# Gated delta-rule attention and routed experts on eight cores: own task lists for the first and last rounds, and identity transposes in TensorE's waits

## The chip, the cores and the metric

The kernel runs on the eight NeuronCores of one Trainium2 chip, each with TensorE (PE), VectorE (DVE), ScalarE (ACT), GpSimd (POOL) and SyncE (SP), which here only issues DMAs. The metric is device time in microseconds: that of the slowest core, lower is better. TensorE's granted clock has two levels here, 2.4 GHz (1.00 in the profile) and 1.2 GHz (0.50).

## The reference

One layer on `x` of 4 sequences x 1024 tokens x 256: attention by a gated delta rule, then experts, each with a residual and a layer norm behind it. Cut to what matters:

```python
mixed = silu(causal_conv4(x @ W_qkv))            # 16 key heads, 32 value heads, 128 wide
q, k = l2norm(q) * 128**-0.5, l2norm(k); beta = sigmoid(x @ W_b)
g = -exp(A_log) * softplus(x @ W_a + dt_bias)
for t in range(1024):                            # state S: 128 x 128 for each value head
    S = S * exp(g[t])
    delta = (v[t] - k[t] @ S) * beta[t]
    S = S + outer(k[t], delta);  o[t] = q[t] @ S
gated = o * silu(x @ W_z)
x = layernorm(x + (rmsnorm(gated) * norm_w) @ W_out)
for e in range(8):                               # top 2 of 8 experts, weights cw
    out += cw[:, e] * ((silu(x @ w0[e]) * (x @ w1[e])) @ wo[e])
x = layernorm(x + out)
```

## The kernel before

Two cores share a sequence. Each has 512 own rows and 512 rows ahead of them (`PRE`, zeros on the first core of a pair), which it computes only to bring the state to where its own rows begin. All eight cores run the same program in three phases, with a barrier behind each.

**Preparation** (`build_prepare`) loads and transposes x (L402), splits it into a rounded part and a rest, multiplies it with the small b and a weights (L411), computes the decays (VectorE L455 to L474, ScalarE's exponentials and logarithm, L418 for running sums), and loads and splits the first head's projection weights (ScalarE L386 copies the rounded part, GpSimd L352 subtracts the rest). GpSimd makes the constants first, the identity `ident` foremost.

**Attention** (`build_attention`) works on 32 groups, a head's 512 rows of either kind; group number g = 2 * head + kind. A task name is a letter, what it does and a part; behind a slash stands the group, or a place. `A_` tasks project, convolve, normalise and transpose q, k and the two values (`A_p`, `A_s`, `A_t`, `A_n`, `A_b`) and project the gate (`A_z`). `D_` and GpSimd's `S_` make decays. `B_` tasks build the inverse of a triangular matrix for each of eight units: `B_kk` multiplies keys (VectorE scales the product, GpSimd's `B_kk` and `B_round` set its diagonal and pairs), `B_t2` transposes, then six levels `B_q0`, `B_x0` ... `B_q5`, `B_x5` alternate between TensorE and VectorE or ScalarE. `L_` (kind PRE) and `F_` (kind OWN) carry the state through chunks of 128 rows, one behind the other: `ks` state product, `w0`, `bw`, `cw`, `sw` state update, with VectorE or ScalarE between any two. `O_` tasks make outputs, gate, normalise and project them (`O_qm`, `O_gt`, `O_out`). `W_` tasks split the next head's weights.

Each engine has its own list of tasks (`ORDER`), which it issues strictly in order; semaphores link the lists. A list is run once for each of 19 rounds, with a lag per task; in rounds 0 to 2 and 15 to 18 the same list is run and the tasks that do not exist there are left out. A middle round handles two groups. TensorE's banks are handed round in the order of its list (`bank_table`).

**Experts** (`build_moe`): layer norm, transposes (L512), router logits (L1606), then eight experts with hidden products (L1582) in four blocks and output products (L1593). Weights are split by ScalarE (`split`, L1626 and L1629) and GpSimd, always for two experts ahead. In the code before, `split(e + 2)` follows `hidden(e)` on ScalarE.

The places that the change touches:

## Time and profile before

| what | us |
|---|---|
| median of 3 runs (1167.45 to 1170.52) | 1169.38 |
| the profiled execution | 1168.81 |
| its span on core 6, the slowest | 1167.1 |
| spans of the eight cores | 1159.9 to 1167.1 |
| preparation, to the first projection | 0 to 34.64 |
| attention, rounds 0 to 2 | 34.64 to 173.94 |
| rounds 3 to 14 | 173.94 to 843.28 |
| rounds 15 to 18 | 843.28 to 1008.49 |
| experts | 1008.49 to 1167.1 |

The boundaries between rounds are the starts of the first task of each round in TensorE's list, found by matching TensorE's matmuls to the list one by one. An engine's busy time counts its instructions; the idle time before an instruction is put down to whatever released it last.

### The profile page before, as it was taken

The numbers are of one execution on the slowest core, as the hardware profiler recorded it, in microseconds if no ns is written. First come the engines' busy times: TensorE is split into PE (matmuls) and PEld (weight loads), VectorE is DVE, ScalarE is ACT, GpSimd is POOL, SyncE is SP. The second block draws the span as 40 slices with busy tenths as digits, with TensorE's granted clock in tenths as the row PEclk, the third lists the DMA queues.
The fourth block names the chain that finished last, engine by engine and source line by source line (L and its number), as shares of the span: only waits on it lengthen the run. The fifth ranks groups of instructions, "written<-read, shape, count | busy, mean of one in ns | idle before, by whom it ended". The sixth has DMA issues, their size and how long they took to land. (4 is left out here: it accounts for less than half of the span.)

```text
span 1167.1 us, 29416 instructions; the slowest of 8 cores (1159.9 to 1167.1 us)
## 1 busy us (share of the span) xinstructions
PE 1078.5 (92%) x10292; PEld 952.8 (82%) x10292; DVE 876.5 (75%) x1944; ACT 883.2 (76%) x2373; POOL 635.5 (54%) x697
## 2 busy tenths in 40 slices
PE   3678899999999999999999999999999877599998
PEld 3456788989898989888898989898989765478887
DVE  3658788898989898989888988888898743344445
ACT  3478898989898989899998999898988733244431
POOL 3243556565656555566656565656565422467762
PEclk9889999999999999999999999999999997689999
DMA  2100000000000100000101000000000020223300
GB/s 71 46 14 6 20 2 20 20 20 20 23 26 19 25 15 25 15 24 15 24 16 29 12 27 20 20 20 19 21 2 20 11 64 1 69 95 109 108 1 19
DMA packets 38559, 33.06 MB, mean 28 GB/s; under 512 B 5264, under 2 KB 34192, under 8 KB 38416
## 3 DMA queue, kind: packets, MB, share of 16 engines
q1 hardware_dynamic: 37440, 31.08, 9.5%
q8 instruction: 87, 1.43, 0.5%
q14 instruction: 56, 0.46, 0.1%
q10 hardware_dynamic: 976, 0.10, 0.1%
HBM read 30.65 MB, written 0.52 MB: 27 GB/s over the span
## 5 line engine op out<-in xcount | busy, mean ns | idle before, releaser
L1203 DVE SCALAR_TENSOR_TENSOR at_conv<-bank,conv_w,at_conv 128x511 f32<-128x511 f32 x336 | 250.1, 744 | 11.4 <-ACT at_conv L995 5.4
L752 PE MATMUL bank<-x_s,w_s 128*128 128x512 f32 (+1 forms) x768 | 198.8, 393 | 4.0 <-DVE at_conv L1203 2.2
L752 PEld LDWEIGHTS bank<-x_s,w_s 128*128 128x128 f32 x768 | 133.7, 193 | 26.6 <-issue 3.5
L1403 POOL TENSOR_SCALAR_AFFINE_SELECT at_spread<-tab_g 128x1024 fp32r<-128x1024 f32 x64 | 76.2, 1190 | 79.6 <-PE bank L803 74.3
L1265 DVE TENSOR_TENSOR at_x_l<-bank,level_mask 128x512 f16<-128x512 f32 x128 | 88.0, 688 | 34.8 <-PE bank L842 33.7
L886 PE MATMUL bank<-at_resid_r,at_inv_t 128*128 128x128 f32 x512 | 106.4, 293 | 5.2 <-DVE at_resid_r L1294 2.7
L1418 POOL TENSOR_SCALAR_AFFINE_SELECT at_b_t<-at_b_t 128x1024 f32<-128x1024 f32 x32 | 41.2, 1287 | 125.5 <-DVE at_b_t L1238 125.5
L1442 POOL TENSOR_TENSOR at_k_dec<-at_k_tok,at_last_decay 128x256 f32<-128x256 f32 x112 | 68.6, 613 | 69.6 <-PE bank L886 69.6
L1088 ACT ACTIVATE at_inv<-bank 128x512 f16<-128x512 f32 x160 | 97.7, 610 | 10.0 <-PE bank L860 7.5
L1093 ACT ACTIVATE at_inv_h<-bank 128x512 f16<-128x512 f32 x160 | 97.7, 611 | 0.0
L995 ACT ACTIVATE at_conv<-bank,conv_w 128x512 f32<-128x512 f32 x112 | 79.6, 710 | 22.8 <-PE bank L752 17.6
L886 PEld LDWEIGHTS bank<-at_resid_r,at_inv_t 128*128 128x128 f32 x512 | 82.2, 191 | 14.8 <-DVE at_resid_r L1294 6.8
L842 PEld LDWEIGHTS bank<-at_inv,at_b_h 128*128 128x128 f16 x1536 | 62.9, 98 | 32.4 <-issue 15.3
L842 PE MATMUL bank<-at_inv,at_b_h 128*128 128x64 f16 x1536 | 78.3, 194 | 9.6 <-ACT at_inv L1079 6.2
L886 PE MATMUL bank<-at_w_val,at_b_t 128*128 128x128 f32 x512 | 82.4, 289 | 3.6 <-ACT at_w_val L1123 1.8
L854 PE MATMUL bank<-at_inv_h,at_x_l 128*128 128x64 f16 x1536 | 78.3, 194 | 5.7 <-DVE at_x_l L1265 3.9
L1303 DVE TENSOR_TENSOR at_w_val<-at_w_val,bank 128x256 f32<-128x256 f32 x128 | 53.5, 418 | 38.2 <-PE bank L886 35.4
L1582 PE MATMUL bank<-moe_xT,moe_w_s 128*128 128x512 f32 x336 | 79.3, 395 | 2.1 <-DVE moe_h_f L1681 2.1
L886 PE MATMUL bank<-at_w_val,at_k_dec 128*128 128x128 f32 x448 | 75.9, 292 | 3.9 <-DVE at_w_val L1303 1.2
L1008 ACT ACTIVATE at_silu<-at_conv 128x512 f32<-128x512 f32 x112 | 72.4, 646 | 7.9 <-DVE at_conv L1203 7.5
L1426 POOL TENSOR_TENSOR at_inv_h<-at_b_t,pair_mask 128x1024 f16<-128x1024 f32 x32 | 76.1, 2379 | 2.7
L854 PEld LDWEIGHTS bank<-at_inv_h,at_x_l 128*128 128x128 f16 x1536 | 60.1, 98 | 21.1 <-issue 8.1
(192 smaller groups left out, 3061.6 us busy)
## 6 DMA issues: line engine op xcount, KB each, us to landing
w_raw<-in_w_proj SPq DMA_DIRECT2D x60, 128.0 KB, 2.7
moe_w_raw<-in_w SPq DMA_DIRECT2D x14, 512.0 KB, 5.7
at_w_o<-in_w_out SPq DMA_DIRECT2D x16, 256.0 KB, 2.7
w_raw<-in_w_proj SPq DMA_DIRECT2D x15, 256.0 KB, 3.1
moe_wo_raw<-in_wo SPq DMA_DIRECT2D x7, 512.0 KB, 8.4
w_raw_first<-in_w SPq DMA_DIRECT2D x2, 512.0 KB, 7.6
w_raw<-in_w_proj SPq DMA_DIRECT2D x1, 768.0 KB, 4.6
pre_x_pre<-in_x SPq DMA_DIRECT2D x1, 512.0 KB, 4.2
```

The source lines that it names most:

```text
L752: last = mm(a_bank(name, g)[:, 0:cols.stop - cols.start], w_s[:, a, kt, w_cols(j)], x_s[:, b, kt, cols], start=(n == 0), stop=(n == KT * 3 ...
L842: last = mm(bank_b[0][:, u * P // 2:(u + 1) * P // 2], b_h[:, g % 2, u, :], even_blocks(inv[:, g % 2, u, :], s), start=True, stop=True)
L854: last = mm(bank_b[1][:, u * P // 2:(u + 1) * P // 2], x_l[l][:, u, :], odd_blocks(inv_h[:, g % 2, u, :], s), start=True, stop=True)
L886: last = mm(c_bank(name, on)[:, h * P:(h + 1) * P], lhs_of(on, h), rhs[:, on.kind, h, :], start=True, stop=True)
L995: last = copy(conv[:, j % 2], bank[:], ACT.Copy, scale=conv_w[:, g // KINDS, tap:tap + 1])
L1088: copy(even_blocks(inv[:, g % 2], s), bank_b[0][:].rearrange(shaped, u=UNITS, s=s), ACT.Copy).then_inc(inv_ready[l].sem, 1)
L1093: copy(odd_blocks(new, s), bank_b[1][:].rearrange(shaped, u=UNITS, s=s), ACT.Copy).then_inc(inv_t_ready[l].sem, 1)
L1203: tap = nc.vector.scalar_tensor_tensor(rows, ahead, weight, rows, ALU.mult, ALU.add)
L1265: nc.vector.tensor_tensor(even_blocks(x_l[l][:], s), bank_b[0][:].rearrange("p (u k s) -> p u k s", u=UNITS, s=s), mask.to_broadcast([P, U ...
L1403: nc.gpsimd.affine_select(out=spread[:].rearrange("p q u i -> p (q u) i"), in_=parts_of.unsqueeze(2).to_broadcast([P, 2 * HALF, P]), compa ...
L1426: nc.gpsimd.tensor_tensor(inv_h[:, g % 2], b_t[:, g % SLOTS], consts["pair_mask"][:].unsqueeze(1).to_broadcast([P, UNITS, P]), ALU.mult).t ...
L1582: last = mm(psum[2 * (m % 2) + w][:], w_of(e, a, w, kt)[:, m * P:(m + 1) * P], xT[:, x, kt, :], start=(n == 0), stop=(n == 3 * KT - 1))
```

## The change

Rounds 0 to 2 and 15 to 18 get lists of their own for every engine, `FIRST` and `LAST`, with the same tasks as before in another order; in `FIRST` the number behind the slash is the place s (the group for A, B and D), in `LAST` it counts from 32. `CLOCK_FILL` puts so many transposes of the identity ahead of a task on TensorE, into the bank that the task writes next (196 in all). TensorE transposes the identity also in the preparation (36, two times 9, 40, 25 and 5) and in the experts (20 and 10). In the preparation SP issues the first weights when the first half of x is in, no longer behind the small loads, and waits for the convolution weights; ScalarE rounds the weights ahead of the b/a sums and not behind the logarithm; GpSimd's subtraction is cut into four. In the experts ScalarE's `split` becomes `split_w` and `split_wo`; those of expert 2 move to behind the routing exponential and behind the second tanh of expert 1.

```diff
-ROUNDS = HK + 2 + max(lag for order in ORDER.values() for _, _, lag in order)
+REGULAR = range(3, HK - 1)
+FIRST = {
+    "tensor": places("""
+        A_p0/0 A_p1/0 A_p2/0 D_0/0 A_t0/0 A_p3/0 D_1/0 A_b0/0 B_kk/0 A_p0/1 A_t2/0 B_t2/0 A_p1/1 B_q0/0 B_x0/0 B_q1/0
+        A_t0/1 A_t3/0 B_x1/0 D_0/1 B_q2/0 B_x2/0 A_p2/1 B_q3/0 A_t1/1 D_1/1 A_p3/1 B_x3/0 A_b0/1 B_q4/0 A_p0/2 B_x4/0
+        B_kk/1 B_q5/0 A_t2/1 B_x5/0 A_b1/1 L_w00/2 L_bw0/2 A_p2/2 L_cw0/2 B_t2/1 L_sw0/2 A_t0/2 B_q0/1 L_ks1/2 B_qk/1
+        A_p3/2 L_w01/2 B_x0/1 D_0/2 L_bw1/2 B_q1/1 A_t3/1 L_cw1/2 B_x1/1 D_1/2 B_q2/1 L_sw1/2 A_b0/2 B_x2/1 A_p0/3
+        B_q3/1 L_ks0/3 A_p1/2 B_x3/1 A_t2/2 L_w00/3 B_q4/1 B_kk/2 L_bw0/3 A_t3/2 B_x4/1 A_p1/3 L_cw0/3 D_0/3 L_sw0/3
+        B_q5/1 A_t0/3 L_ks1/3 B_t2/2 A_p2/3 B_x5/1 B_q0/2 A_p3/3 B_x0/2 L_w01/3 A_b0/3 B_q1/2 B_x1/2 D_1/3 B_q2/2
...
+        B_x2/2 A_t1/3 L_bw1/3 B_q3/2 B_kk/3 B_x3/2 L_cw1/3 B_q4/2 L_sw1/3 A_t2/3 B_x4/2 F_ks0/4 B_q5/2 A_p0/4 B_x5/2
...
+    "vector": places("""
+        A_p0/0 A_s0/0 A_p2/0 A_n0/0 A_s2/0 B_kk/0 A_p3/0 A_p0/1 B_q0/0 A_s3/0 A_s0/1 B_q1/0 A_p1/1 B_q2/0 A_n0/1
...
+LAST = {
+    "tensor": places("""
...
+        L_ks1/0 B_q0/-1 L_w01/0 B_x0/-1 L_bw1/0 O_gt/-1 B_q1/-1 F_sw0/0 L_cw1/0 B_x1/-1 F_ks1/0 O_qm0/0 A_z/0 L_sw1/0
+        A_t3/-1 F_w01/0 B_q2/-1 L_ks0/1 F_bw1/0 A_z/1 L_w00/1 F_cw1/0 L_bw0/1 F_sw1/0 B_x2/-1 L_cw0/1 F_ks0/1 B_q3/-1
+        O_qm1/0 O_out/-1 B_x3/-1 L_sw0/1 F_w00/1 B_q4/-1 F_bw0/1 L_ks1/1 B_qk/-1 F_cw0/1 L_w01/1 F_sw0/1 B_x4/-1
+        L_bw1/1 F_ks1/1 B_q5/-1 L_cw1/1 A_t2/-1 O_gt/0 O_qm0/1 B_x5/-1 F_w01/1 F_bw1/1 L_sw1/1 F_cw1/1 F_ks0/2 O_qm1/1
+        O_out/0 F_w00/2 A_z/2 F_bw0/2 F_cw0/2 F_sw0/2 O_gt/1 F_ks1/2 O_qm0/2 F_w01/2 A_z/3 F_bw1/2 F_cw1/2 F_sw1/2
+        O_qm1/2 F_ks0/3 O_out/1 F_w00/3 F_bw0/3 F_cw0/3 F_sw0/3 F_ks1/3 O_gt/2 O_qm0/3 F_w01/3 F_bw1/3 F_cw1/3 O_qm1/3
+        O_out/2 O_gt/3 O_out/3
...
+CLOCK_FILL = {key: int(count) for key, count in (place.split(":") for place in """
+    A_t0/0:22 A_b0/0:8 B_kk/0:5 A_t2/0:12 B_t2/0:5 B_x0/0:5 B_q1/0:4 B_x2/0:6 B_x5/0:5 L_w00/2:3 L_bw0/2:4
+    L_sw1/2:5 L_w00/32:3 L_cw0/32:4 L_bw0/33:2 F_bw0/33:3 L_w01/33:3 F_bw1/33:5 F_cw0/34:4 F_sw0/34:4
+    O_gt/33:3 O_qm0/34:3 F_cw1/34:4 F_sw1/34:4 O_out/33:5 F_bw0/35:5 F_cw0/35:4 F_sw0/35:4 F_ks1/35:5
+    O_qm0/35:3 F_bw1/35:6 F_cw1/35:4 O_qm1/35:4 O_gt/35:25 O_out/35:5
+""".split())}
 A_BANK_USES = [f"A_{n}" for n in "p0 p1 p2 p3 t0 t1 t2 t3 b0 b1 z".split()]
...
-def run_pipeline(engine, mine):
-
-    for r in range(ROUNDS):
+def sequence(engine):
+
+    for name, s in FIRST[engine]:
+        yield name, subject(name, s), s
+    for r in REGULAR:
         for name, which, lag in ORDER[engine]:
-            on = subject(name, 2 * (r - lag) + which)
+            s = 2 * (r - lag) + which
+            on = subject(name, s)
             if on is not None:
-                mine[name](on)
+                yield name, on, s
+    for name, s in LAST[engine]:
+        yield name, subject(name, 2 * HK + s), 2 * HK + s
+
+
+def run_pipeline(engine, mine, ahead=None):
+
+    for name, on, s in sequence(engine):
+        if ahead is not None:
+            ahead(name, on, CLOCK_FILL.get(f"{name}/{s}", 0))
+        mine[name](on)
 
 
...
-            sp.wait_ge(small_in, 80)
+            sp.wait_ge(x_in[0], 16)
             sp.dma_start(w_raw[:], d["w_proj"][0]).then_inc(w_loaded, 16)
-            sp.dma_start(conv_w[:], d["conv_w"].rearrange("k p t -> p k t")).then_inc(w_loaded, 16)
+            sp.dma_start(conv_w[:], d["conv_w"].rearrange("k p t -> p k t")).then_inc(conv_in, 16)
+            sp.wait_ge(conv_in, 16)
 
...
-            nc.gpsimd.tensor_tensor(w_s[:, 1], w_raw[:], w_s[:, 0].bitcast(F32), ALU.subtract)
+            for kt in range(KT):
+                for cols in (slice(0, 3 * P), slice(3 * P, 6 * P)):
+                    nc.gpsimd.tensor_tensor(w_s[:, 1, kt, cols], w_raw[:, kt, cols], w_s[:, 0, kt, cols].bitcast(F32),
+                                            ALU.subtract)
...
+            act.wait_ge(w_loaded, 16)
+            copy(w_s[:, 0], w_raw[:], ACT.Copy).then_inc(w_hi, 1)
...
-            act.wait_ge(w_loaded, 32)
-            copy(w_s[:, 0], w_raw[:], ACT.Copy).then_inc(w_hi, 1)
...
+            def keep_clock(times):
+                for _ in range(times):
+                    nc.tensor.transpose(psum[6][:, 0:P], consts["ident"][:], consts["ident"][:])
...
+            keep_clock(36)
...
+                keep_clock(9)
...
+            keep_clock(40)
+            pe.wait_ge(exp_done, 2)
+            keep_clock(25)
...
+            pe.wait_ge(decay_exp, 2)
+            keep_clock(5)
...
-            run_pipeline("tensor", mine)
+            def keep_clock(name, on, times):
+
+                if not times:
+                    return
+                if name in A_BANK_USES:
+                    wait_a_bank(name, on)
+                    bank = a_bank(name, on)
+                elif name in FRONT_BANK_USES:
+                    wait_front_bank(name, on)
+                    bank = front
+                elif name in C_BANK_USES:
+                    wait_c_bank(name, on)
+                    bank = c_bank(name, on)
+                else:
+                    bank = psum[7]
+                for _ in range(times):
+                    nc.tensor.transpose(bank[:, 0:P], ident[:], ident[:])
+
+            run_pipeline("tensor", mine, keep_clock)
...
+            keep_clock(20)
             transpose_rows(pe, nc, psum, acc, rows_ln, consts["ident"][:], range(2, CH)).then_inc(t_done, KT)
+            keep_clock(10)
...
+                    if e == 1 and m == 1:
+                        split_wo(2)
...
+                        split_w(2)
...
-            split(0)
+            split_wo(0)
             for kt in range(KT):
                 act.wait_ge(t_done, kt + 1)
                 copy(xT[:, 0, kt, :], psum[kt][:], ACT.Copy).then_inc(t_hi, 1)
-            split(1)
+            split_w(1)
+            split_wo(1)
             for e in range(NEXP):
                 hidden(e)
-                if e + 2 < NEXP:
-                    split(e + 2)
+                if 1 <= e < NEXP - 2:
+                    split_w(e + 2)
+                    split_wo(e + 2)
```

## Rows read from the trace of the kernel before

**Rows 1.** Windows, core 6: busy time (instructions) of each engine, granted clock, DMA.
```profile
core 6: us, PE busy (x) PEld busy (x) DVE busy (x) ACT busy (x) POOL busy (x), PEclk, DMA share, GB/s
34.64:173.94 139.30, 114.52 (x1147) 95.40 (x1148) 104.21 (x212) 106.19 (x285) 59.78 (x68) 0.93 0.08 18
396.97:452.70 55.73, 55.52 (x595) 49.96 (x592) 49.02 (x110) 50.53 (x143) 33.06 (x39) 1.00 0.08 21
899.21:954.24 55.03, 47.84 (x486) 41.10 (x482) 35.21 (x88) 36.05 (x96) 20.68 (x27) 1.00 0.15 40
954.24:994.43 40.19, 27.86 (x121) 22.39 (x119) 12.44 (x34) 10.28 (x33) 9.47 (x11) 0.75 0.00 0
994.43:1008.49 14.06, 9.35 (x28) 7.16 (x29) 5.08 (x10) 4.43 (x14) 9.17 (x9) 0.64 0.00 0
```

**Rows 2.** Timeline of the preparation, core 6: start, duration, instruction, [idle before <-releaser].
```profile
10.08 0.31 ACT L366 ACTIVATE pre_w_ba_s<-pre_w_ba 128x128 fp32r<-128x128 f32 x1 [5.38 <-DMA pre_norm<-in_norm_w]
...
12.43 7.01 PE L411 MATMUL bank<-pre_w_ba_s,x_s 128*128 128x128 f32 x32 [2.18 <-DVE x_s L441]
...
25.69 3.63 POOL L352 TENSOR_TENSOR w_s<-w_raw,w_s 128x1536 fp32r<-128x1536 f32 x1 [17.41 <-ACT w_s L386]
...
26.12 3.49 DVE L463 SCALAR_TENSOR_TENSOR pre_beta_all<-pre_ba,pre_ln_big 128x256 f32<-128x256 f32 x1
...
29.64 0.42 DVE L464 SCALAR_TENSOR_TENSOR pre_g_all<-pre_ba,pre_ln_big 128x256 f32<-128x256 f32 x1
...
30.80 1.22 PE L418 MATMUL bank<-pre_g_all,upto 128*128 128x256 f32 x2 [11.35 <-DVE pre_g_all L466]
```

**Rows 3.** Timeline of TensorE in the preparation on core 4.
```profile
7.50 1.94 PE L402 MATMUL bank<-ident,pre_x_pre 128*128 128x128 f32 x8 [7.50 <-POOL level_mask L314]
...
9.24 1.92 PE L402 MATMUL bank<-ident,acc 128*128 128x128 f32 x8
...
11.70 3.96 PE L411 MATMUL bank<-pre_w_ba_s,x_s 128*128 128x128 f32 x32 [0.54 <-DVE x_s L441]
```

**Rows 4.** Windows of core 4, the stretch behind L411.
```profile
15.00:18.40 3.40, 0.66 (x4) 0.52 (x3) 0.84 (x2) 1.73 (x4) 0.00 (x0) 0.51 0.00 0
```

**Rows 5.** The page's DMA issues: count, size, median us to landing.
```profile
w_raw<-in_w_proj SPq DMA_DIRECT2D x1, 768.0 KB, 4.6
```

**Rows 6.** Timeline of core 6 in the first two rounds of attention.
```profile
52.64 1.06 PE L812 MATMUL bank<-at_kT 128*128 128x128 f32 x8
...
55.60 1.22 DVE L1238 TENSOR_TENSOR at_b_t<-bank,at_decay 128x1024 f32<-128x1024 f32 x1
...
62.71 0.58 PE L842 MATMUL bank<-at_inv,at_b_h 128*128 128x64 f16 x8 [1.21 <-ACT at_inv L1079]
...
80.53 0.41 PE L854 MATMUL bank<-at_inv_h,at_x_l 128*128 128x64 f16 x8 [1.19 <-ACT at_x_l L1108]
...
89.05 0.40 PE L842 MATMUL bank<-at_inv,at_b_h 128*128 128x64 f16 x8 [1.21 <-ACT at_inv L1079]
```

**Rows 7.** Timeline of core 6 at the end of attention.
```profile
986.59 0.61 PE L886 MATMUL bank<-at_w_val,at_k_dec 128*128 128x128 f32 x4
...
987.89 0.70 PE L875 MATMUL bank<-at_state,at_kT 128*128 128x256 f32 x2 [0.70 <-DVE at_state L1321]
...
994.43 1.00 PE L911 MATMUL bank<-at_state,at_qT 128*128 128x256 f32 x2 [0.71 <-DVE at_w_val L1303]
...
1002.88 1.12 PE L923 MATMUL bank<-ident,at_o_tok 128*128 128x128 f32 x4 [3.93 <-POOL at_o_tok L1457]
...
1004.77 3.71 PE L932 MATMUL bank<-at_w_o,at_o_T 128*128 128x256 f32 x8 [0.78 <-ACT at_o_T L1158]
```

**Rows 8.** Timeline of core 6 at the start of the experts.
```profile
1017.05 8.08 PE L1582 MATMUL bank<-moe_xT,x_s 128*128 128x512 f32 x24 [2.01 <-DVE moe_xT L1701]
...
1034.79 5.60 PE L1582 MATMUL bank<-moe_xT,moe_w_s 128*128 128x512 f32 x24
...
1037.61 1.90 ACT L1626 ACTIVATE moe_w_s<-moe_w_raw 128x2048 fp32r<-128x2048 f32 x1
...
1042.52 7.28 PE L1582 MATMUL bank<-moe_xT,moe_w_s 128*128 128x512 f32 x24 [2.12 <-DVE moe_h_f L1681]
```

More of the change, by code:

```diff
@@ L61, in parts, with places @@
     return [(part[:-2], int(part[-1]), int(lag)) for part, lag in (slot.split(":") for slot in order.split())]
+def places(order):
+    return [(place.split("/")[0], int(place.split("/")[1])) for place in order.split()]
 ORDER = {
@@ L170, in bank_table @@
     table, order = {}, []
-    for r in range(ROUNDS):
-        for name, which, lag in ORDER["tensor"]:
-            if name in uses:
-                on = subject(name, 2 * (r - lag) + which)
-                if on is not None and not (name in ("L_ks0", "L_ks1") and on.c == 0):
-                    before = order[-banks] if len(order) >= banks else None
-                    table[use_key(name, on)] = (len(order) % banks, before)
-                    order.append((name, on))
+    for name, on, _ in sequence("tensor"):
+        if name in uses and not (name in ("L_ks0", "L_ks1") and on.c == 0):
+            before = order[-banks] if len(order) >= banks else None
+            table[use_key(name, on)] = (len(order) % banks, before)
+            order.append((name, on))
     return table
@@ L259, in build_prepare @@
         small_in = sem("small_in")
-        w_loaded, w_hi = sem("w_loaded"), sem("w_hi")
+        w_loaded, w_hi, conv_in = sem("w_loaded"), sem("w_hi"), sem("conv_in")
         xT_done, xT_hi, xT_lo = sem("xT_done"), sem("xT_hi"), sem("xT_lo")
@@ L1598, in output, with keep_clock @@
                     last.then_inc(o_done, 1)
+            def keep_clock(times):
+                for _ in range(times):
+                    nc.tensor.transpose(psum[7][:, 0:P], consts["ident"][:], consts["ident"][:])
+            keep_clock(20)
             transpose_rows(pe, nc, psum, acc, rows_ln, consts["ident"][:], range(2, CH)).then_inc(t_done, KT)
+            keep_clock(10)
             pe.wait_ge(t_lo, KT)
@@ L1618, in _, with split_w, split_wo @@
             copy = nc.scalar.activation
-            def split(e):
-                raw_w, raw_wo, w_in_e, wo_in_e, count = raw(e)
-                if e:
-                    act.wait_ge(w_in_e, count * 32)
-                    wait(act, h_done[MT - 1], e - W_SLOTS + 1)
-                    copy(w_s[:, e % W_SLOTS, 0], raw_w, ACT.Copy).then_inc(w_hi, 1)
+            def split_w(e):
+                raw_w, _, w_in_e, _, count = raw(e)
+                act.wait_ge(w_in_e, count * 32)
+                wait(act, h_done[MT - 1], e - W_SLOTS + 1)
+                copy(w_s[:, e % W_SLOTS, 0], raw_w, ACT.Copy).then_inc(w_hi, 1)
+            def split_wo(e):
+                _, raw_wo, _, wo_in_e, count = raw(e)
                 act.wait_ge(wo_in_e, count * 16)
```

81 lines of the change are left out of this document (added).

## The prediction

> **What bounds the kernel now.** I read the windows by stage first. They split the profiled execution into preparation (0 to 34.64 us), attention rounds 0 to 2 (to 173.94), twelve like rounds (to 843.28), rounds 15 to 18 (to 1008.49) and the experts. In a middle round TensorE is busy 55.52 of 55.73 us [rows 1]: it sets the pace there, and the change leaves those rounds alone. Its matter is the ends. In the first three rounds TensorE is busy 114.52 of 139.30 us at a mean granted clock of 0.93; of rounds 15 to 18 the part up to 954.24 has 47.84 of 55.03, the next 40.19 us have 27.86 at 0.75, and the last 14.06 have 9.35 at 0.64 [rows 1]. The chip grants 1.2 or 2.4 GHz, so 0.75 means half the time at the lower level. These stretches wait on chains that run from engine to engine, and then compute slowly because TensorE had idled.
>
> Then the timeline. One trap: the page prints clock 1.00 for the preparation, but the trace has no clock record from that time, and the durations say otherwise. L411's 32 matmuls take 7.01 us on core 6 [rows 2] and 3.96 on core 4, which had run 16 transposes back to back just before (7.50, 9.24) [rows 3]. So core 6 prepares at 1.2 GHz.
>
> **The sum** is made against the profiled execution: 1168.81 us, span 1167.1, 0.6 under the median of 1169.38.
>
> *Price of a filler.* Eight transposes at half clock take 1.94 us [rows 3]: 0.24 us each; at full clock half, 0.12. There are 124 in the preparation, 84 in rounds 0 to 2, 112 in rounds 15 to 18, 30 in the experts. A filler costs nothing inside a wait and its whole length in front of ready work: from 0 to 42 us for all 350 at full clock. I take them as hidden where the task behind them waited before, and name the exceptions.
>
> *Do they hold the clock?* On core 4 the only work of TensorE since the start is those 16 transposes, and L411 right behind them runs at full rate [rows 3]; the clock then fell behind L411, at 0.51 in the next stretch [rows 4]. So transposes raise it here. The Trainium skill says the opposite (TensorE: Matmul & The Clock Gate, Part 4: PE-mode transpose): the full clock does not engage for transposes, since they do not count as work in the same way. By that rule the sum would be the rival "no clock" below; core 4 speaks against it, and I go by core 4.
>
> *Preparation, -4.* L411 at full clock: -3.0 (7.01 to 3.96). The weight split of GpSimd (L352, 3.63 us) has run under L463, which takes 3.49 us on VectorE where L464, same form, needs 0.42 [rows 2]; ScalarE's copy and the split now move ahead of the b/a products, GpSimd's part in four pieces: -3.1. Against that: the first 36 fillers, 4.3 to 8.6 us long, start when the identity is made, soon after the start, and may hold up the transposes of x by 1 us; but ScalarE reads those only behind the small loads and its first copy, from 10.4 on [rows 2]: 0 to +1, I take 0. ScalarE's weight copy now stands ahead of its copies of the b/a sums and waits for weights that land 4.6 us after their issue [rows 5], so near 10 to 12, before the first sums are done: 0. SP now issues the 768 KB of weights when the first x is in, so they compete with the small loads that release ScalarE at 10.08 [rows 2]: 0 to +3, I take +1. The 65 fillers behind L411 need 7.8 us at full clock, 15.6 at half, and the wait there shrinks from 11.35 [rows 2] to 8.3: 0 to +7; clock falls behind L411 on core 4, but 40 transposes should raise it again: +0.7. The five behind the last exponential stand before the barrier: +0.6. SP's new wait for the convolution weights ends long before that barrier: 0. Sum -3.8, taken as -4; bounds -7 and +3.
>
> *Rounds 0 to 2, -12.5.* The task sets per round stay; only their order changes. (a) Up to the first level product at 62.71 the chain is serial. Key products end at 53.70, yet VectorE multiplies them at 55.60 [rows 6]: the convolutions A_p3/0 and A_p0/1, which stood ahead of B_kk/0 in its list, now stand behind. On TensorE, A_p0/1 and A_t2/0 no longer stand ahead of B_kk/0, and D_0/0 goes ahead of A_t0/0, which lets GpSimd's spread pass the key norm. I take -6: 1.9 for VectorE, 4 for the rest, which on the chain can lie between 0 and 7. (b) From the last level of group 0 (80.53) to the first of group 1 (89.05) pass 8.52 us [rows 6], because B_kk/1, the multiply, two GpSimd passes and B_t2/1 run after that level. Now B_kk/1 stands ahead of B_q5/0: -3 (bounds 0 and -8). (c) B_t2/2 goes ahead of B_x5/1 and B_kk/3 ahead of B_x3/2: two more hand-overs, but TensorE is nearly full there: -2 (0 to -5). (d) 0.07 of 139.3 us missing clock is 9.8 us; most of that lies in (a) and under waits, so -1.5. Sum -12.5. Floor: 114.5 less 9.8 is 105 of pure work, and the first chain leaves TensorE idle 11 us at best, so at most about -22; at least -4.
>
> *Rounds 15 to 18, -17.* Up to 954.24 TensorE waits 7.2 of 55.03 us [rows 1]; three chains run side by side (states of heads 14 and 15, last inverse), and the new list puts A_z/32 and A_z/33 earlier and the last inverse's levels later, so the states go first: -4 (0 to -7). From 954.24 to 994.43 head 15's last four chunks run one behind the other, 10.0 us each. The last chunk at full clock took 6.54 us from its state product (987.89) to its outputs (994.43); the state update that the other three add is 1.30 (986.59 to 987.89) [rows 7]. Four and three of these make 30.1: -10. The tasks that fill its gaps (O_out of 33, A_z of 34 and 35) are longer than the waits of 0.7 us that they stand in [rows 7], and five fillers (0.6) about fill one; so not under 26, and with the clock gained alone 37: -14 to -3. The tail: 25 fillers (3.0 us) fit the 3.93 us wait ahead of the last O_gt, and O_out then takes half of its 3.71 [rows 7]; O_qm1 and O_gt give the rest of -3 (0 to -3.5).
>
> *Experts, -6.3.* Fillers warm the clock under the layer norm, so the first 24 hidden products take 5.60 instead of 8.08: -2.5. ScalarE split expert 2 (from 1037.61 on) between hidden(0) and hidden(1), so tanh of expert 1 came late and TensorE waited 2.12 us for h_f at 1042.52, after which it ran 24 products in 7.28 instead of 5.60 [rows 8]. Now split_w(2) lies in the routing wait and split_wo(2) behind the second tanh: -2.1 and -1.7. GpSimd's order is unchanged; it is next late: its low part of expert 1's first block follows split_wo(2), but TensorE needs what hangs on it only after output(0). Bounds -1 and -8.
>
> Together -4 -12.5 -17 -6.3 = -39.8: **1129 us**.
>
> **Rivals.**
> - *The chains keep the pace.* Reordering wins only the low ends: -4 in front, 0 -3 -3 behind, and -4 -6.3 stay: 1149. For it: positions in TensorE's list move by a few us of work only, and ScalarE (50.5 of 55.7) and VectorE (49.0) are nearly as full [rows 1]. Against it: the hand-overs named above are waits on order, not on length.
> - *Near the floors.* -22 in front, -7 -14 -3.5 behind, -10 elsewhere: 1112. Against it: every engine issues in order, and three are nearly full in between.
> - *No clock.* Transposes leave the clock where it is. Then the 65 fillers behind L411 take 15.6 us in a wait of 8.3 (+7.3), L411 keeps its 7.0, and with -3.1, +1.2 and +1 the preparation loses 6.4; in front -11 for the order and +5 for fillers at half clock; behind -4 -4, and +2 since 25 fillers take 6.0 us; experts -2.1: -7.7, 1161. This is what the rule of the Trainium skill named above would do; core 4's rows are against it.
> - *Slower: fillers in front of ready work.* In rounds 0 to 2 and 15 to 18, 196 fillers at 0.12 are 23.5 us on TensorE, which issues in order. If the new lists leave no waits where the fillers stand, all of it lands on the path. That decides when the lists themselves save under 23.5 -10.3 = 13 us; if they save none, 1182. For it: five fillers are 0.6 us, against waits of 0.7 [rows 7]. Against it: the chain of head 15 must wait five times a chunk for other engines, whatever the order.
>
> **How the numbers follow.** Forecast 0.60 (its own range 1117 to 1142), chains 0.15, floors 0.12, no clock 0.07, slower 0.06. The range 1107 to 1152 leaves out the last two (0.13), a third of the chains case and a few parts of the floors case: 0.20. A measurement of this kernel tells 0.3%, 3.5 us, from no change. Faster by more: 0.60 +0.15 +0.12 and 0.05 of the no-clock case, 0.92; within: 0.02; slower: 0.06.
>
> **What would show it.** Preparation: L411 near 4 us, L463 near 0.5, first L752 near 30.6 instead of 34.64; if small loads end later than 11, the new weight load was the price. Front: first L842 near 55, round 3 (first L911 of chunk pair 5, now 173.94) about 16.5 earlier. Behind: state products of the last chunks 7 to 8 us apart, granted clock near 1.0 from 954 on. Experts: no 2 us wait in front of the third block of expert 1. I am wrong if the middle rounds change length, if transposes run at 0.24 us throughout, or if the fillers are followed by tasks whose data were long ready.

## The result and the profile after

The changed kernel takes 1143.48 us against 1169.5 for the kernel before: ratio 0.9777, 95% interval 0.9762 to 0.9792. Times and ratios here and below leave out the executions in which one die ran clearly longer at a lower clock. That is 26.0 us less, where 39.8 were forecast. It lies inside the range of 1107 to 1152, but 1.5 us above the forecast's own range (1117 to 1142), towards the rival in which the chains keep the pace (1149). The profiled execution has a span of 1141.6 us on its slowest core, now core 5; the eight lie between 1136.2 and 1141.6.

The windows of core 5 over the stages of [rows 1], in the same columns; the second is a middle round.

```profile
core 5: us, PE busy (x) PEld busy (x) DVE busy (x) ACT busy (x) POOL busy (x), PEclk, DMA share, GB/s
35.42:164.47 129.05, 118.22 (x1232) 99.58 (x1233) 108.02 (x212) 104.49 (x285) 60.62 (x71) 0.99 0.07 20
387.77:443.50 55.73, 55.52 (x591) 49.95 (x591) 49.04 (x110) 50.51 (x143) 32.98 (x39) 1.00 0.08 21
836.12:894.52 58.40, 55.51 (x583) 49.17 (x582) 50.69 (x110) 48.78 (x137) 31.96 (x37) 1.00 0.04 11
894.52:945.24 50.72, 47.41 (x498) 42.45 (x494) 34.49 (x85) 35.49 (x92) 21.02 (x26) 1.00 0.14 43
945.24:976.89 31.65, 27.99 (x187) 23.21 (x187) 13.03 (x36) 9.11 (x32) 8.24 (x10) 1.00 0.00 1
976.89:987.78 10.89, 8.77 (x57) 7.49 (x57) 5.44 (x11) 4.44 (x14) 7.01 (x8) 1.00 0.01 2
```

The middle round has not changed. In the last two stretches the granted clock is 1.00, where it was 0.75 and 0.64. But attention starts at 35.42, no earlier than before (34.64). TensorE's busy time counts the fillers too.

The stages of all kernels below, in us, medians of the eight cores of the profiled execution (boundaries found as in [rows 1]): preparation; rounds 0 to 2; on to the round-15 task O_qm0/29; on to F_ks0/34, where head 15's last four chunks begin; these, to O_qm1/35; the tail; the experts. The last column is the range over the cores at which the small loads release ScalarE.

| kernel | prep. (range) | 0-2 | to 29 | to 34 | last chain | tail | experts | release |
|---|---|---|---|---|---|---|---|---|
| before | 34.98 (30.86-35.72) | 138.25 | 669.37 | 110.98 | 36.64 | 13.93 | 157.74 | 9.3-11.2 |
| changed | 32.59 (29.66-35.42) | 128.95 | 671.58 | 109.12 | 31.64 | 10.89 | 153.09 | 10.7-14.0 |
| no_fillers | 34.92 (32.58-35.95) | 131.02 | 671.32 | 109.58 | 31.19 | 14.41 | 154.70 | 11.0-14.4 |
| old_lists_fillers | 33.62 (29.27-36.12) | 137.29 | 669.50 | 112.30 | 37.87 | 10.88 | 152.83 | 11.1-14.8 |
| tail_from_16 | 32.35 (29.65-35.90) | 128.89 | 669.57 | 110.47 | 31.64 | 10.88 | 152.83 | 11.0-14.6 |
| double_fillers | 34.94 (30.53-35.41) | 133.98 | 671.42 | 110.81 | 35.09 | 11.54 | 152.40 | 10.8-14.3 |
| small_loads_first | 31.10 (29.78-32.40) | 128.92 | 671.48 | 109.09 | 31.65 | 10.89 | 153.82 | 10.6-11.9 |
| conv_late | 34.02 (29.13-35.61) | 128.96 | 671.49 | 109.12 | 31.64 | 11.64 | 153.06 | 11.0-14.2 |
| hold_clock_early | 32.05 (31.36-33.53) | 128.94 | 671.38 | 109.02 | 31.64 | 11.68 | 153.06 | 10.6-14.5 |
| split_early | 33.73 (30.55-35.95) | 129.01 | 671.59 | 109.10 | 31.65 | 10.89 | 151.56 | 10.8-14.6 |
| old_splits | 33.16 (30.11-36.28) | 128.94 | 671.57 | 109.11 | 31.65 | 12.42 | 155.82 | 11.1-14.4 |
| combined | 32.80 (31.48-33.41) | 129.47 | 669.39 | 108.96 | 31.63 | 10.88 | 152.33 | 9.6-11.2 |
| combined2 | 31.46 (30.45-33.74) | 130.26 | 669.67 | 109.02 | 31.64 | 10.88 | 152.35 | 10.6-11.7 |
| changed_again | 32.61 (29.00-35.48) | 128.93 | 671.62 | 109.11 | 31.64 | 10.88 | 153.12 | 9.9-14.1 |

The preparation of the changed kernel, timeline of core 5 (L411 is L543 now, L366 is L492, L352 is L477, L463 is L600):

```profile
7.02 0.34 SPq L411 DMA_DIRECT2D w_raw<-in_w_proj  x1
...
14.03 0.31 ACT L492 ACTIVATE pre_w_ba_s<-pre_w_ba 128x128 fp32r<-128x128 f32 x1 [9.00 <-DMA pre_norm<-in_norm_w]
...
16.39 6.34 PE L543 MATMUL bank<-pre_w_ba_s,x_s 128*128 128x128 f32 x32 [4.38 <-DVE x_s L578]
17.91 3.87 POOL L477 TENSOR_TENSOR w_s<-w_raw,w_s 128x384 fp32r<-128x384 f32 x4 [9.64 <-ACT w_s L500]
...
22.54 9.65 PE L525 MATMUL bank<-ident 128*128 128x128 f32 x65
...
29.44 0.42 DVE L600 SCALAR_TENSOR_TENSOR pre_beta_all<-pre_ba,pre_ln_big 128x256 f32<-128x256 f32 x1
...
30.57 0.42 DVE L603 TENSOR_TENSOR pre_g_all<-pre_g_all,pre_a_log 128x256 f32<-128x256 f32 x1
...
32.03 0.60 PE L553 MATMUL bank<-pre_g_all,upto 128*128 128x256 f32 x2
```

And on core 4 of the same execution:

```profile
10.72 0.31 ACT L492 ACTIVATE pre_w_ba_s<-pre_w_ba 128x128 fp32r<-128x128 f32 x1 [5.72 <-DMA pre_norm<-in_norm_w]
...
13.08 3.73 PE L543 MATMUL bank<-pre_w_ba_s,x_s 128*128 128x128 f32 x32 [0.69 <-DVE x_s L578]
...
16.64 7.32 PE L525 MATMUL bank<-ident 128*128 128x128 f32 x65
...
25.90 0.70 PE L553 MATMUL bank<-pre_g_all,upto 128*128 128x256 f32 x2 [1.95 <-DVE pre_g_all L603]
...
27.79 1.04 PE L525 MATMUL bank<-ident 128*128 128x128 f32 x5 [0.75 <-ACT tab_c L517]
...
29.66 6.74 PE L889 MATMUL bank<-x_s,w_s 128*128 128x512 f32 x18 [0.84 <-PEq L321]
```

Against [rows 2], L600 no longer shares its time with GpSimd's split (0.42 instead of 3.49). On core 5 the small loads end 3.95 us later than on core 6 before; TensorE idles 4.38 us behind its fillers, and L543 runs mostly at half clock again (granted 0.56 from 16.39 to 22.70). On core 4 they end at 10.72, the idle time is 0.69, and L543 takes 3.73.

The 65 fillers behind L543 (L525) do opposite things on the two cores. On core 5 they begin at half clock and end after the data of the next task, the running sums L553 (L418 before), are ready: VectorE has g at 30.99 (30.57 + 0.42), the sums start at 32.03. That is 1.03 us of fillers in front of ready work. On core 4 they run at full clock, and TensorE then waits 1.95 us for g. Behind that wait the clock falls: the five closing fillers take 1.04 us instead of 0.76 on core 5, and the first 18 projections 6.74 (granted clock 0.50) instead of 3.68.

The first inverses, core 5, against the last three of [rows 6]:

```profile
59.53 0.41 PE L979 MATMUL bank<-at_inv,at_b_h 128*128 128x64 f16 x8
...
77.21 0.41 PE L991 MATMUL bank<-at_inv_h,at_x_l 128*128 128x64 f16 x8 [0.21 <-ACT at_x_l L1263]
...
83.44 0.40 PE L979 MATMUL bank<-at_inv,at_b_h 128*128 128x64 f16 x8
```

The first level now starts 24.11 us behind the start of attention (59.53 - 35.42), before 28.07 (62.71 - 34.64); from group 0's last level to group 1's first pass 6.23 us instead of 8.52.

The passage from attention to the experts, core 5 (the other ends are in [rows 7] and [rows 8]; L1582 is L1737 now):

```profile
984.91 5.04 POOL L1619 TENSOR_TENSOR x_s<-w_raw_first,x_s 128x512 fp32r<-128x512 f32 x4
...
987.82 0.69 DVE L1501 TENSOR_TENSOR acc<-acc,bank 128x512 f32<-128x512 f32 x1 [0.21 <-PE bank L1069]
...
991.53 0.22 ACT L1821 ACTIVATE moe_w_gate_s<-w_gate 128x16 fp32r<-128x16 f32 x1 [5.80 <-PEq L321]
...
997.38 5.89 PE L1737 MATMUL bank<-moe_xT,x_s 128*128 128x512 f32 x24 [0.92 <-DVE moe_xT L1870]
1003.11 2.74 PE L1767 MATMUL bank<-moe_w_gate_s,moe_xT 128*128 128x8 f32 x24
1005.70 7.40 PE L1737 MATMUL bank<-moe_xT,x_s 128*128 128x512 f32 x24
...
1012.94 11.04 PE L1737 MATMUL bank<-moe_xT,moe_w_s 128*128 128x512 f32 x48
```

The last line is expert 1: its 48 hidden products run in 11.04 us without a wait, where the two halves took 5.60 and 7.28 with 2.12 between them [rows 8]. The first product takes 5.89 instead of 8.08; the second half of expert 0 (1005.70) still takes 7.40, as before (7.39). GpSimd's last split of the attention (984.91 + 5.04 = 989.95), however, now ends 1.44 us behind VectorE's last addition (988.51), and every engine enters the experts 1.6 us after it. On core 5 before, the same split ran from 1000.45 for 5.03 us and ended 0.64 us ahead of the last addition (1005.43 + 0.69): a new wait.

### The profile page after: what moved, and what is told of

It is laid out like the page before. It is cut to its first block and busy times, and to the rows that moved or that the text cites. A ratio compares the mean times of both kernels' runs of the same rounds, so it can differ in the third digit from the quotient of the medians.

```text
span 1141.6 us, 30119 instructions; the slowest of 8 cores (1136.2 to 1141.6 us)
## 1 busy us (share of the span) xinstructions
PE 1097.7 (96%) x10642; PEld 976.6 (86%) x10642; DVE 880.2 (77%) x1944; ACT 881.6 (77%) x2373; POOL 636.8 (56%) x700
## 5 line engine op out<-in xcount | busy, mean ns | idle before, releaser
L889 PE MATMUL bank<-x_s,w_s 128*128 128x512 f32 (+1 forms) x768 | 196.0, 388 | 0.9 <-PEq L321 0.8
L889 PEld LDWEIGHTS bank<-x_s,w_s 128*128 128x128 f32 x768 | 131.2, 189 | 21.9 <-issue 1.1
L1369 DVE SCALAR_TENSOR_TENSOR at_silu<-at_silu,at_conv 128x512 f32<-128x512 f32 x112 | 79.7, 722 | 2.9 <-ACT at_silu L1163 2.8
L1737 PE MATMUL bank<-moe_xT,moe_w_s 128*128 128x512 f32 x336 | 77.7, 390 | 0.2 <-DVE moe_h_f L1850 0.2
L1221 ACT ACTIVATE at_decay<-bank,tab_b 128x128 f32<-128x128 f32 x256 | 75.7, 414 | 2.8 <-PE bank L940 2.5
```

Source lines behind the costliest of these rows:

```text
L889: last = mm(a_bank(name, g)[:, 0:cols.stop - cols.start], w_s[:, a, kt, w_cols(j)], x_s[:, b, kt, cols], start=(n == 0), stop=(n == KT * 3 ...
L1369: nc.vector.scalar_tensor_tensor(silu[:, j % 2], silu[:, j % 2], 1.0, conv[:, j % 2], ALU.add, ALU.mult).then_inc(silu_done[j], 1)
L1737: last = mm(psum[2 * (m % 2) + w][:], w_of(e, a, w, kt)[:, m * P:(m + 1) * P], xT[:, x, kt, :], start=(n == 0), stop=(n == 3 * KT - 1))
```

## The experiments

**No fillers.** All counts to zero: `CLOCK_FILL = {}`, and each `keep_clock(36)`, `(9)`, `(40)`, `(25)`, `(5)`, `(20)`, `(10)` to `keep_clock(0)`.

> The changed kernel without any of the idle transposes (none in the preparation, none in the attention's end rounds, none ahead of the experts); the lists and the moved splits stay. Theory: the transposes hold TensorE's clock, so without them the projection of the two small weights (L543 in the changed kernel) takes 6.3 to 7.0 us on all cores instead of 3.7 to 4.0 on three of them, rounds 0 to 2 last about 1.5 us longer (130.5 instead of 129.0), the last four state products' stage some 3 us longer (34.5 instead of 31.6), the experts 2 to 2.5 us longer: 1150 to 1152 us in all. Rival, transposes do nothing for the clock: the granted clock of every stage stays as it is and the time is that of the changed kernel, 1143 to 1144. Rival, transposes stand in front of ready work and cost more than they give: 1138 to 1141.

Measured: 1152.99 us, ratio 0.9852 [0.9831, 0.9873], just over the 1150 to 1152 expected. Core 5, the projection and the stretch from O_qm1/35 to the end of attention:

```profile
16.58 7.01 PE L538 MATMUL bank<-pre_w_ba_s,x_s 128*128 128x128 f32 x32 [3.20 <-DVE x_s L573]
```

```profile
976.87:991.77 14.90, 10.19 (x28) 7.53 (x29) 5.42 (x11) 4.43 (x14) 9.09 (x9) 0.61 0.00 0
```

L538 (L543 of the changed kernel) takes 7.0 us on all eight cores, the tail is granted 0.61 instead of 1.00, so both rivals fall: the fillers are worth 8.8 us ((0.9852 - 0.9777) x 1170.9; the two intervals leave some 3 us either way). They earn it elsewhere than I wrote: 3.5 us in the tail, 2.1 in rounds 0 to 2, 1.6 in the experts, 2.3 in the preparation, and nothing in the last chain (31.19 without, 31.64 with), where 3 us were expected. There the granted clock stays at 0.93 or 0.94 on five cores without any filler; the three with 0.86 to 0.89 take 32.2 to 32.5 us.

**Old lists, with the fillers.** `sequence` yields only the repeated `ORDER`:

```diff
-    for name, s in FIRST[engine]:
-        yield name, subject(name, s), s
-    for r in REGULAR:
+    for r in range(0, HK + 3):
...
-    for name, s in LAST[engine]:
-        yield name, subject(name, 2 * HK + s), 2 * HK + s
```

> The changed kernel with the task lists of the kernel before in all rounds (the rounds 0 to 2 and 15 to 18 in the repeated order), and all the transposes in front of the same tasks. Theory: the lists carry most of the attention's gain; rounds 0 to 2 go back to 137 to 138 us, round 15 back to 56, the last chain of state products back to 34 to 36, the tail to 13 or 14: 1155 to 1159 us in all. Rival, the clock carries it: rounds 0 to 2 stay under 132 and the end of the attention stays within 3 us of the changed kernel, 1144 to 1148 in all.

Measured: 1159.59 us, ratio 0.9900 [0.9883, 0.9918]. The lists are worth 14.4 us ((0.9900 - 0.9777) x 1170.9; again some 3 us either way) and the theory holds, except that the tail stays at 10.88, as that gain is the fillers', and that the last chain is longer than expected (37.87, on cores 5 and 6 40.4). With the kernel before and the one without fillers, two by two: from before, the lists give 7.2 us in rounds 0 to 2 (138.25 to 131.02) and 5.4 in the last chain; they give nothing on the way to F_ks0/34 (669.37 + 110.98 = 780.35 before, 780.90 with the lists alone).

**Round 15 in the repeated order.**

```diff
-REGULAR = range(3, HK - 1)
+REGULAR = range(3, HK)
...
+    done = {(name, 2 * (HK - 1 - lag) + which) for name, which, lag in ORDER[engine]}
     for name, s in LAST[engine]:
-        yield name, subject(name, 2 * HK + s), 2 * HK + s
+        if (name, 2 * HK + s) not in done:
+            yield name, subject(name, 2 * HK + s), 2 * HK + s
```

> The changed kernel with round 15 in the repeated order again and the list of the last rounds, without the tasks of round 15, from there on. Theory: the new list does work of later rounds in round 15 and is paid back later, so the 4.4 us that rounds 14 and 15 now lose come back (round 15 at 56 us instead of 58.4), but the stretch up to the first state product of head 15's third chunk goes from 50.8 back to 54 to 55: the sum changes by less than 1.5 us, 1142.5 to 1145. Rival, the delay in round 15 is a plain loss: 1139 to 1140. Rival, the early start of head 15's chunks is what shortens the last chain: that chain goes from 31.6 back towards 36.6 and the time rises to 1148 to 1150.

Measured: 1142.68 us, ratio 0.9766 [0.9749, 0.9784], not to be told from the changed kernel. The 2.0 us before O_qm0/29 come back and 1.35 are paid behind it; the last chain stays at 31.64. Work is only moved along a stretch in which TensorE is busy 102.9 of 109.1 us (the two rows of round 15 and on to F_ks0/34 above): with this work, another order could save at most the 6.2 us that are left.

**Twice the fillers in the attention.** `for _ in range(2 * times)`.

> The changed kernel with twice the transposes in the attention's rounds (392 instead of 196, the 196 more are 21 us of TensorE at the full clock). Theory: the 84 of the first rounds fill most of the 9.5 us that TensorE has idle there, and the last chain has 3.6 us idle, so twice as many push ready work back: rounds 0 to 2 grow by 3 to 7 us, the last chain and the tail by 2 to 4 together, 1149 to 1155 us. Rival, the transposes stand only in waits that something else ends, with room: no stage grows by over 1 us, 1143 to 1145. Rival, all of it is paid: 21 us more, 1165.

Measured: 1153.66 us in the profiled execution. Rounds 0 to 2 grow by 5.0, the last chain by 3.5, the way to F_ks0/34 by 1.7, the tail by 0.7: about half of the 21 us is paid, and the other half still fits into waits.

**Small loads first.**

```diff
-            sp.wait_ge(x_in[0], 16)
+            sp.wait_ge(small_in, 80)
             sp.dma_start(w_raw[:], d["w_proj"][0]).then_inc(w_loaded, 16)
```

> The changed kernel with the load of the first projection weight and of the convolution's weights behind the small loads again, as before the change; all else stays. Theory: the early 768 KB load is what delays the small loads to 10.7 to 14.0 us, and the longer wait lets the clock fall again; with the wait back the small loads release ScalarE at 9.3 to 11.2 us on all cores, L543 takes 4 us on all cores, attention starts near 30 on all of them, and the time falls by 3.5 to 5 us to 1139 to 1140. Rival, the early load pays for itself because the split of the weight would otherwise be late: the split (L500) now ends after 17 us and attention starts at 33 to 35 all the same: 1143 to 1145. Rival, the cores differ for another reason: release times spread over 10.7 to 14 us as before, no change.

Measured: 1142.28 us, ratio 0.9759 [0.9741, 0.9776]. The release is at 10.6 to 11.9, the latest start of attention at 32.40 instead of 35.42. The late releases go, as the theory says, though not back to 9.3 to 11.2; L543 takes 3.73 to 5.17 us, not 4 on all cores. The time misses the expected 1139 to 1140, and its interval overlaps the changed kernel's. On core 2 the weights now come late, and ScalarE's copy of them (L500) stands ahead of its copies of the products:

```profile
11.33 0.31 ACT L492 ACTIVATE pre_w_ba_s<-pre_w_ba 128x128 fp32r<-128x128 f32 x1 [5.79 <-DMA pre_norm<-in_norm_w]
...
18.04 1.48 ACT L500 ACTIVATE w_s<-w_raw 128x1536 fp32r<-128x1536 f32 x1 [4.36 <-DMA w_raw<-in_w_proj]
```

**Only the convolution's weights late.** `sp.wait_ge(small_in, 80)` between the two loads.

> The changed kernel with the 768 KB weight load still early, but the convolution's weights (128 KB in pieces under 512 B) behind the small loads. It tells which of the two loads delays the small ones. Theory, the large load takes the bandwidth: the small loads release ScalarE at 10.7 to 14.0 us as in the changed kernel, and the median start of attention stays at 32 to 33 us. Rival, the many small pieces of the convolution's weights stand in the same DMA engines' way: release at 9.3 to 11.9 us on all cores and a median start of 30 to 31.

Measured: 1144.73 us in the profiled execution; the release is still at 11.0 to 14.2, the median start at 34.02 (over the 32 to 33 expected, with five cores late). So it is the 768 KB load, as far as one execution of eight cores tells.

**The clock held up to the small weights.** `keep_clock(45)` ahead of `pe.wait_ge(ba_split, 1)`.

> The changed kernel with 45 more transposes of the identity behind those of the second half of x, ahead of the wait for the split small weights; the loads stay as in the changed kernel. Theory, the late cores lose twice, by the later small loads and by the clock that falls in the 4 us of waiting behind the nine transposes: with the wait filled, L543 takes 3.7 to 4.0 us on every core, also where the small loads come at 13 to 14 us, and attention starts there at 32 to 33 instead of 35 us. Rival, the clock falls for another reason than the empty wait: L543 still takes 6 to 7 us on the late cores and attention starts at 35.

Measured: 1142.06 us, one run. L544 (L543 there) takes 3.73 or 3.74 us on all eight cores. Core 5, with its small loads later still than in the changed kernel:

```profile
10.48 6.06 PE L525 MATMUL bank<-ident 128*128 128x128 f32 x54
14.31 0.31 ACT L492 ACTIVATE pre_w_ba_s<-pre_w_ba 128x128 fp32r<-128x128 f32 x1 [9.33 <-DMA pre_norm<-in_norm_w]
...
16.67 3.73 PE L544 MATMUL bank<-pre_w_ba_s,x_s 128*128 128x128 f32 x32
```

Attention starts there at 33.01 instead of 35.42, and on no core later than 33.53. A late core lost twice, as the theory says: by the loads and by the clock. One run of the whole kernel (1142.06) doesn't tell it from the changed kernel.

**Half of the first expert's split earlier.** The first two copies of ScalarE go behind its last `F_w01`, the first two subtractions of GpSimd behind the rms of the chunk pair before:

```diff
-                if on.m == 2 * HK - 1:
                     inverse_deviation(pool, nc.gpsimd, power, rows_ln, range(0, 2))
-                    for w in range(2):
-                        for kt in range(KT):
+                if on.m >= 2 * HK - 2:
+                    w = on.m - (2 * HK - 2)
+                    for kt in range(KT):
...
```

> The changed kernel with one half of the first expert's weight split (two copies of ScalarE, two subtractions of GpSimd) done a chunk earlier, in waits of both engines; nothing else moves. Theory: the tail has become so short that GpSimd's 5.04 us of subtractions end 1.4 us after VectorE's last addition and hold the change from the attention to the experts; with half of them earlier, the change follows VectorE's addition, the experts' stage loses 1.3 to 1.5 us (152.4 to 152.5 at the fastest cores less as much) and the time is 1142 to 1143. Rival, the change of stages has a fixed price and GpSimd's end doesn't matter: no change, within 0.3 us.

Measured: 1143.27 us, ratio 0.9759 [0.9736, 0.9783]; the total can't tell, the profile can. Core 0:

```profile
981.43 2.55 POOL L1621 TENSOR_TENSOR x_s<-w_raw_first,x_s 128x512 fp32r<-128x512 f32 x2
984.33 0.69 DVE L1502 TENSOR_TENSOR acc<-acc,bank 128x512 f32<-128x512 f32 x1 [0.20 <-PE bank L1069]
986.56 0.22 ACT L1823 ACTIVATE moe_w_gate_s<-w_gate 128x16 fp32r<-128x16 f32 x1 [4.32 <-PEq L321]
```

GpSimd ends first, and the experts begin 1.54 us behind VectorE's addition instead of 3.02. Tail and experts together are 161.7 us on four cores, under the 163.2 of the changed kernel's best; on the other four they are 164.7 to 164.9. On three of these the last eight products of the attention run slow (3.48 to 3.68 us instead of 1.99), so that VectorE's addition is the last end anyway, and the second block of the experts takes 7.4 us as above; on the fourth that block takes 8.65. So the gain is there only where the clock holds, and no run here removes these slow blocks.

**The old order of the splits.** ScalarE's `split(e)` as in the kernel before; the 30 fillers stay.

> The changed kernel with ScalarE's splits of the experts' weights in the order of before; the 30 transposes ahead of the experts stay. Theory: the order of the splits alone closes the 2.1 us before the second half of expert 1's first product, and the product behind that gap runs slow as a result, so the experts' stage goes from 152.3 (fastest cores) back to 154.4 to 156, the gap of about 2 us stands there again, and the first product of the experts stays at 5.9 us. Rival, with the clock held the splits come in time anyway: no gap, 152.3 on the fastest cores.

Measured: 1159.31 us, one run, whose time cores 2 and 3 set with 182 to 183 us for tail and experts at a granted clock of 0.97, so I read the others. On four of these six, tail and experts are 166.7 to 166.9, 2 us over the changed kernel's usual 164.7; on the other two they are 168.2. Core 0, the second half of expert 0 and the two halves of expert 1:

```profile
1002.54 7.39 PE L1737 MATMUL bank<-moe_xT,x_s 128*128 128x512 f32 x24
1009.77 5.61 PE L1737 MATMUL bank<-moe_xT,moe_w_s 128*128 128x512 f32 x24
1017.49 5.69 PE L1737 MATMUL bank<-moe_xT,moe_w_s 128*128 128x512 f32 x24 [2.12 <-DVE moe_h_f L1842]
```

The gap is back to the hundredth, so the order of the splits closes it. The product behind it is fast all the same, here and on all cores but core 7 (7.27). In the kernel before, too, it took 7.2 to 7.3 us on four cores and 5.7 on the other four, behind the same gap: the 1.7 us between the two don't follow from the gap alone, and what decides them stays open.

**Combined.** Small loads first, `keep_clock(45)`, round 15 repeated, half of the split earlier.

> Four of the edits tried, together: the large load behind the small ones, the 45 transposes that hold the clock until the small weights are split, round 15 in the repeated order, and one half of the first expert's split a chunk earlier. Theory, each gives what it gave alone, since they lie in different stages: L543 at 3.7 us and a start of attention at 29.5 to 31 us on all cores, 0.7 us less up to the last chain, 1.5 us less at the change to the experts where the last products are at the full clock; against the changed kernel (0.9777 of before, 1145 us on a chip with 1171 before) 4.5 to 7 us less on the slowest core, 1138 to 1140.5. Rival, another core or stage takes the gain (the slowest core is then slow at the end, by 1.5 us for each stretch at half clock): 1141 to 1143.

Measured: 1141.44 us, ratio 0.9729 [0.9666, 0.9792]: over the expected 1138 to 1140.5, and by this wide interval not to be told from the changed kernel. L546 (L543) takes 3.74 us on every core, but attention starts at 31.5 to 33.4. Core 2:

```profile
10.86 6.06 PE L527 MATMUL bank<-ident 128*128 128x128 f32 x54
...
12.10 2.48 DVE L581 TENSOR_TENSOR x_s<-bank,x_s 128x512 fp32r<-128x512 f32 x4 [0.28 <-ACT x_s L500]
...
16.67 3.74 PE L546 MATMUL bank<-pre_w_ba_s,x_s 128*128 128x128 f32 x32
```

The small loads release ScalarE here at 11.18. On core 4 of the changed kernel L543 starts 2.36 us behind the release (13.08 - 10.72); here that would be near 13.5, but the 54 fillers in a row hold it up to 16.67. Fillers in front of ready work, 3 us: my slower rival, made by hand. The counts that are right for late loads are wrong for early ones.

**Combined, with two mends.** 16 fillers for 45, and ScalarE's weight copy between its two copies of the product.

> As the combination before, with two edits in the preparation: 16 instead of 45 transposes ahead of the wait for the split small weights (the 45 ended 2.8 to 3.2 us after x and the weights were ready), and ScalarE's copy of the first weight (L502 there) between its two copies of the small projection's halves, so that a late load of that weight no longer stands ahead of the first. Theory: L543's product starts 2.3 us after the small loads' release on every core and takes 3.7 to 4 us, attention starts at 28.5 to 31 us instead of 31.5 to 33.4, and the time is 2 to 2.5 us under that combination's (about 1137.5 to 1139 where before takes 1171). Rival, with 16 the clock falls again on the cores with late loads: L543 5 to 6 us there, a start of 31 to 33, 1139.5 to 1141.

> The changed kernel itself, on the same chip as the combination beside it, to compare the two directly and to see in a second execution which cores have late small loads. Theory: release spreads over 10.7 to 14.5 us again, on other cores than 0, 5 and 7, and L543 takes over 6 us on those released after 13 us and about 4 on those before 11; ratio to before 0.977. Rival: it is always the same cores, so the place of the core decides.

Measured side by side: 1141.74 us, ratio 0.9742 [0.9712, 0.9771], against 1144.32, ratio 0.9765 [0.9735, 0.9796]. The intervals overlap, but the five executions of the one (1140.43 to 1142.0) all lie below the five of the other (1143.08 to 1145.49): 2.6 us. The combined kernel misses its expected time (1137.5 to 1139) by some 3 us. L545 (L543) is 3.73 to 3.74 everywhere, so the clock rival falls; but on core 2, and likewise on cores 0, 5 and 6, the weights land late:

```profile
18.04 1.49 ACT L506 ACTIVATE w_s<-w_raw 128x1536 fp32r<-128x1536 f32 x1 [1.74 <-DMA w_raw<-in_w_proj]
19.43 0.36 ACT L503 ACTIVATE pre_ba<-bank 128x256 f32<-128x256 f32 x1
...
28.80 1.17 PE L555 MATMUL bank<-pre_g_all,upto 128*128 128x256 f32 x2 [3.39 <-DVE pre_g_all L605]
```

Where L506 starts at 15.4 to 16.0, attention starts at 30.5 to 30.8; where it starts at 17.3 to 18.0, at 32.1 to 33.7. Either order of the loads makes some core wait for the other. And rounds 0 to 2 take 1.3 us more (130.26 against 128.93). The trace points to the 65 fillers once more: with L545 fast on every core they end 2.1 to 3.4 us before the sums (L555, L553 in the changed kernel), the five closing ones then take 0.96 to 1.33 us instead of 0.76, and the first 18 projections 5.0 to 6.7 us on all eight cores, where in the changed kernel they do so on two. That this is the cause is not shown: no run changes these 65 alone, and on some cores of other runs the clock held through a wait of 1.2 to 1.9 us.

In the second execution of the changed kernel the late cores are 1, 4 and 6 (13.3 to 14.1), in the first 0, 3, 5 and 7: the place of the core doesn't decide. The release alone doesn't decide over L543 either: it takes 6.2 and 6.5 us on cores 1 and 4, as expected, but 5.26 on core 6, and 6.71 on core 3, released at 11.86.

## Why the prediction was half right

Slowest core to slowest core, core 6 before and core 5 after, forecast and measured by the boundaries of [rows 1]:

| term | forecast | measured |
|---|---|---|
| preparation | -4 | +0.8 |
| rounds 0 to 2 | -12.5 | -10.25 |
| rounds 3 to 14 | 0 | +2.3 |
| rounds 15 to 18 up to F_ks0/34 | -4 | -1.8 |
| last four chunks | -10 | -8.5 |
| tail | -3 | -3.2 |
| experts | -6.3 | -4.8 |

**Direction and mechanisms** stood in the main: the lists and the clock together, the fillers mostly hidden (the exceptions are 1.03 us on core 5 and 0.45 in the last chain, 31.19 to 31.64), full clock behind most of them, the 2.12 us gap closed. The Trainium skill (TensorE: Matmul & The Clock Gate, Part 4: PE-mode transpose) says against it that the full clock does not engage for transposes. That doesn't hold in this case: with them the tail is granted 1.00, without 0.61, and L543 takes 3.73 or 3.74 us on all eight cores behind 54 of them in a row (hold_clock_early), 7.0 on all eight without any (no_fillers).

**The preparation** is the step that failed, 4.8 us. I priced the early weight load at "+1" out of "0 to +3" on the small loads alone. Slowest core to slowest core it measures +3.95 (14.03 against 10.08; in the medians of the eight cores 2.4). That opened an empty wait of 4.38 us in which the clock fell again, so that of the "-3.0" of L411 only 0.7 came on core 5, and none on cores 0 and 7 (7.01); these three end last. The "-3.1" of the weight split came whole (3.49 to 0.42). The 65 fillers, priced at "+0.7", stand 1.03 us in front of ready sums, and what lies behind them gives 0.45 back: 3.95 - 0.67 - 3.07 + 1.03 - 0.45 = +0.8. The load's term was mis-sized, and two terms that I added hang together; the sign that I had named for it, small loads later than 11, is there. The Trainium skill (DMA: Bandwidth & Descriptors, Issuing engines are not separate DMA queues) says that transfers started by the scalar, sync or gpsimd engine run on the same 16 DMA engines and interleave. The releases agree: here ScalarE starts the small loads and SyncE the weights, and the small ones end at 10.6 to 11.9 with the 768 KB behind them (small_loads_first), at 11.0 to 14.2 with them beside (conv_late).

**On the way to F_ks0/34** I let idle time of 7.2 us give 4. Together with rounds 3 to 14 nothing came (+0.5). The list does work of later rounds earlier, and TensorE, busy 102.9 of 109.1 us there, pays it back at once; tail_from_16 shows the exchange.

**Rounds 0 to 2**: term (a) gave 4.0 instead of 6 (the start to the first level, 28.07 to 24.11), (b) 2.3 instead of 3; (c) and (d) together the rest, 4.0 for 3.5. My split into order (11) and clock (1.5) measures 7.2 and 2.1 in the medians: the order was oversized.

**The last chunks**: I costed 30.1 us and 31.65 came, by the order alone (31.19 without fillers). "With the clock gained alone 37" stands at 37.87 in the median with the old lists and the fillers, but before it was 36.64 there, so on a usual core the clock alone gains nothing. The base was one of the two worst cores (40.19; the median 36.64), so a usual core gains 5.0, and the kernel 8.5 only since core 6 set its time. That the measured -8.5 comes near the -10 is in part the luck of that base.

**The experts**: the gains came. The first product and what follows it up to expert 1 take 15.56 us instead of 17.74, expert 1's hidden products 11.04 instead of 15.0: together -6.1. Against that stands the new wait of 1.44 us for GpSimd's last split, net 1.0: from the last output product to the first hidden product pass 9.60 us instead of 8.56. The "-1.7" holds for four of the eight cores only, as the product behind the gap took 5.7 us before on the others. I had named GpSimd as "next late" only behind expert 1, not at the barrier ahead.

## What to carry to other kernels

When a load is moved earlier, price what it delays on every core, then what the delayed step had been covering: here the clock. Filler counts fit one timing only: too few let the clock fall, too many stand in front of ready work, and the same count is both on different cores, as the 65 behind L543 are on cores 4 and 5. Ahead of a barrier, shortening one engine's tail makes the next engine's unrelated work the end.

## What the runs showed of the hardware

Eight cores of one execution of one program get their first small loads 1.9 us apart in the kernel before (9.3 to 11.2) and 3.3 us apart with the 768 KB load beside them (10.7 to 14.0), and which core is late changes from one execution to the next. A VectorE operation of 128 x 256 that takes 0.42 us took 3.49 on all eight cores beside GpSimd's weight split, and 0.42 or 0.43 in every run where the two lie apart. Transposes of the identity raise and hold TensorE's granted clock, but five of them don't bring it back: on core 4 of the changed kernel, behind an empty wait of 1.95 us, the closing five take 1.04 us and the first 18 products 6.74, against 0.76 and 3.68 on core 5, where no such wait stands.
